# A two-layer graph network: the first layer's ring of gathered rows doubled to 32, ten partial sums in PSUM added four quads later

### What is the reference?

```python
h = jnp.maximum(_layernorm(x, axis=-1), 0.0)
row, col = edge_index[0], edge_index[1]
w = edge_weight[:, None]
x_fwd = segment_sum(w * h[col, :128], row, num_segments=n) / clip(deg_row, 1.0)[:, None]
x_bwd = segment_sum(w * h[row, 128:], col, num_segments=n) / clip(deg_col, 1.0)[:, None]
x = x + concatenate([x_fwd, x_bwd], axis=-1)
h = jnp.maximum(_layernorm(x, axis=-1), 0.0)
# second layer: 8 attention heads, joined, then one output attention layer,
# each: segment_sum(exp(-leaky_relu(s_src[src] + s_dst[dst])) * h[dst], src)
x = x + _L1_gnn_ref(h, ..., edge_index)
```

### What was edited?

The first layer gets 32 row buffers, the second 16 in `scratch2`, whose column of ones VectorE writes after the last use of that space (`rows_made`). There are ten sums, two side by side in each of five banks (3 to 7), and the two sums of a quad share a bank. VectorE adds the sums of quad q - 4 after the one-hots of quad q, both of them once the whole quad has been multiplied, and the matmul waits for free sums once a quad. The one-hot ring stays at 16, and the second layer keeps its ring. `s_odd` and `s_node` move to the end of `scratch2`.

```diff
--- before.py
+++ after.py
@@ -40,6 +40,8 @@
 WIDEST = max(CUT[1], CHUNKS - CUT[1])
 SPREAD = 52
 RING = 2
+ROWS0 = 2 * SLOTS
+SUMS0 = 10
 FIELDS = 6 * P
 SLOT_W = BATCH * (FIELDS + WIDEST) // 2
 BLOCK = 5
@@ -102,7 +104,7 @@
         lo_i, tile_f, pos, pos_i = row_of(0).bitcast(I32), row_of(1), row_of(2), row_of(3).bitcast(I32)
         rank = row_of(4, 2 * COLS).rearrange("p (a c) -> p a c", a=2)
         mask_now = row_of(6).bitcast(BF16).rearrange("p (a c) -> p a c", a=2)
-        s_odd, s_node = row_of(4, WIDEST), row_of(5, WIDEST)
+        s_odd, s_node = scratch2[:, 5 * COLS:5 * COLS + WIDEST], scratch2[:, 6 * COLS:6 * COLS + WIDEST]
         iota_i = row_of(2, 512).bitcast(I32)
         stage = row_of(0, 2 * W1).rearrange("p (a c) -> p a c", a=2)
 
@@ -166,6 +168,17 @@
         rows_near = sb("rows_near", [P, SLOTS // 2, W1])
         rows_far = given[:, :, :].rearrange("p a c -> p (a c)")[:, 0:SLOTS // 2 * W1].rearrange("p (a c) -> p a c", c=W1)
         rows0 = rows_near[:, :, :].rearrange("p a c -> p (a c)")[:, 0:SLOTS * (HALF + 1)].rearrange("p (a c) -> p a c", c=HALF + 1)
+
+        more_rows0 = scratch2[:, 0:SLOTS * (HALF + 1)].rearrange("p (a c) -> p a c", c=HALF + 1)
+
+        def row0(n):
+
+            return (rows0 if n % ROWS0 < SLOTS else more_rows0)[:, n % SLOTS, :]
+
+        def sum0(g):
+
+            at = g % 2 * (HALF + 1)
+            return bank[3 + g % SUMS0 // 2][:, at:at + HALF + 1]
 
         chunk_rows = rows_near[:, :, :].rearrange("p a c -> p (a c)")[:, SLOTS * (HALF + 1):SLOTS * (HALF + 1) + BATCH * WIDEST // 2]
         oh_chunk = [a.bitcast(BF16).rearrange("p (j c) -> p j c", c=WIDEST) for a in (scratch[:, BATCH * FIELDS // 2:SLOT_W], chunk_rows)]
@@ -234,7 +247,8 @@
         tab_ab = sem("tab_ab")
         tab_1 = [sem(f"tab_1{i}") for i in range(2)]
         tab_2 = [sem(f"tab_2{i}") for i in range(2)]
-        gathered = [sem(f"gathered{i}") for i in range(SLOTS)]
+        gathered = [sem(f"gathered{i}") for i in range(ROWS0)]
+        rows_made = sem("rows_made")
         chunks_summed = sem("chunks_summed")
         oh_ready = {o: sem(f"oh_ready_{o}") for o in "SD12"}
         sum_ready = {o: sem(f"sum_ready_{o}") for o in "12"}
@@ -338,19 +352,22 @@
             nc.gpsimd.memset(xs[:, T - 1, :], 0.0).then_inc(pad_row, 1)
             nc.gpsimd.memset(work[:, :, C:HD], 0.0).then_inc(acc_zeroed, 1)
 
-            def gather(table, to, order, c):
+            def gather(table, to, order, c, landed):
 
                 nc.gpsimd.indirect_dma_start(
                     out=to, out_offset=None, in_=table[:, :],
                     in_offset=bass.IndirectOffsetOnAxis(ap=s_idx[order][:, c:c + 1], axis=0),
-                ).then_inc(gathered[c % SLOTS], 16)
+                ).then_inc(landed, 16)
 
             def gather_layer0(phase, order, table):
                 for c in range(CHUNKS):
                     if c in CUT:
                         pool.wait_ge(edges_sorted, phase * 2 + CUT.index(c) + 1)
-                    pool.wait_ge(chunks_summed, phase * CHUNKS + c + 1)
-                    gather(table, rows0[:, c % SLOTS, 0:HALF], order, c)
+                    n = phase * CHUNKS + c
+                    if n == SLOTS:
+                        pool.wait_ge(rows_made, 1)
+                    pool.wait_ge(chunks_summed, n + 1)
+                    gather(table, row0(n)[:, 0:HALF], order, c, gathered[n % ROWS0])
 
             def gather_layer1(o, table, width):
                 for c in range(CHUNKS):
@@ -358,7 +375,7 @@
                         pool.wait_ge(msg_ready[o], c + 1 - SLOTS)
                     elif c >= SLOTS:
                         pool.wait_ge(sum_ready[o], (c - SLOTS) // GP + 1)
-                    gather(table, row_slots(c % SLOTS, 1)[:, 0, 0:width], "S", c)
+                    gather(table, row_slots(c % SLOTS, 1)[:, 0, 0:width], "S", c, gathered[c % SLOTS])
 
 
             linked = [0]
@@ -445,9 +462,10 @@
             def scale_rows(o, phase, q):
 
                 for k in range(QUAD):
-                    c, slot = q * QUAD + k, (q * QUAD + k) % SLOTS
-                    act.wait_ge(gathered[slot], 16 * (phase * ROUNDS + c // SLOTS + 1))
-                    nc.scalar.activation(rows0[:, slot, 0:HALF], rows0[:, slot, 0:HALF], ACT.Copy,
+                    c = q * QUAD + k
+                    n = phase * CHUNKS + c
+                    act.wait_ge(gathered[n % ROWS0], 16 * (n // ROWS0 + 1))
+                    nc.scalar.activation(row0(n)[:, 0:HALF], row0(n)[:, 0:HALF], ACT.Copy,
                                          scale=s_w[o][:, c:c + 1]).then_inc(rows_scaled, 1)
 
             def normalise(t):
@@ -645,10 +663,10 @@
                 for k in range(QUAD):
                     c = q * QUAD + k
                     g, slot = c // GP, c % SLOTS
-                    if k % GP == 0:
-                        pe.wait_ge(sum_free[o], g + 1)
+                    if k == 0:
+                        pe.wait_ge(sum_free[o], g + QUAD // GP)
                     pe.wait_ge(rows_scaled, phase * CHUNKS + c + 1)
-                    nc.tensor.matmul(bank[4 + g % 4][:, 0:HALF + 1], oh[:, slot, :], rows0[:, slot, :],
+                    nc.tensor.matmul(sum0(g), oh[:, slot, :], row0(phase * CHUNKS + c),
                                      start=(k % GP == 0), stop=(k % GP == GP - 1)).then_inc(chunks_summed, 1)
 
             pe.wait_ge(w_evac, 1)
@@ -783,10 +801,10 @@
             v.tensor_scalar(ident[:, :], iota_f[:, 0:P], row_f[:, :], None, ALU.is_equal)
             link(v.tensor_scalar(before[:, :], iota_f[:, 0:P], row_f[:, :], None, ALU.is_gt))
             dve.sem_inc(consts_made, 1)
-            dve.sem_inc(chunks_summed, SLOTS)
+            dve.sem_inc(chunks_summed, ROWS0)
             dve.sem_inc(col_free, RING)
             for o in "SD":
-                dve.sem_inc(sum_free[o], 4)
+                dve.sem_inc(sum_free[o], SUMS0)
 
             def tile_statistics(t):
 
@@ -908,7 +926,8 @@
 
             def one_hots(o, phase, q):
 
-                dve.wait_ge(chunks_summed, phase * CHUNKS + q * QUAD + QUAD)
+                if phase or q >= SLOTS // QUAD:
+                    dve.wait_ge(chunks_summed, ROWS0 - SLOTS + phase * CHUNKS + q * QUAD + QUAD)
                 v.tensor_tensor(oh[:, q * QUAD % SLOTS:q * QUAD % SLOTS + QUAD, :],
                                 iota_f[:, 0:P].unsqueeze(1).to_broadcast([P, QUAD, P]),
                                 s_lo[o][:, q * QUAD:(q + 1) * QUAD].unsqueeze(2).to_broadcast([P, QUAD, P]),
@@ -923,27 +942,27 @@
 
                 for j in range(2):
                     g = q * 2 + j
-                    dve.wait_ge(chunks_summed, SLOTS + phase * CHUNKS + GP * (g + 1))
-                    add_group(o, acc[o], tiles[j], g, bank[4 + g % 4][:, 0:HALF + 1], 4)
+                    dve.wait_ge(chunks_summed, ROWS0 + phase * CHUNKS + QUAD * (q + 1))
+                    add_group(o, acc[o], tiles[j], g, sum0(g), SUMS0)
 
             def layer0(o, phase, between):
 
                 for q in range(QUADS):
-                    if q % 4 == 0:
-                        tiles = tile_numbers(mybir.EngineType.DVE, o, TILE_AT + 2 * q - 4, 8)
                     one_hots(o, phase, q)
-                    if q >= 2:
-                        add_sums(o, phase, q - 2, tiles[q % 4 * 2:q % 4 * 2 + 2])
+                    if q >= 4:
+                        if q % 4 == 0:
+                            tiles = tile_numbers(mybir.EngineType.DVE, o, TILE_AT + 2 * q - 8, 8)
+                        add_sums(o, phase, q - 4, tiles[q % 4 * 2:q % 4 * 2 + 2])
                     part, po, h, b = part_beside(phase, q)
                     if b is not None:
                         place_batch(part, po, h, b)
                         if b == BATCHES - 1:
                             merge(part, po, h)
                     between(q)
-                tiles = tile_numbers(mybir.EngineType.DVE, o, TILE_AT + GROUPS - 4, 4)
-                for j in range(2):
-                    add_sums(o, phase, QUADS - 2 + j, tiles[2 * j:2 * j + 2])
-                dve.wait_ge(sum_free[o], GROUPS + 4)
+                tiles = tile_numbers(mybir.EngineType.DVE, o, TILE_AT + GROUPS - 8, 8)
+                for j in range(4):
+                    add_sums(o, phase, QUADS - 4 + j, tiles[2 * j:2 * j + 2])
+                dve.wait_ge(sum_free[o], GROUPS + SUMS0)
 
             def degrees(o):
 
@@ -990,6 +1009,7 @@
                 place_batch(0, "S", 0, b)
             merge(0, "S", 0)
             chunks_and_lanes("D", 1, None)
+            v.memset(more_rows0[:, :, HALF:HALF + 1], 1.0).then_inc(rows_made, 1)
 
             dve.wait_ge(acc_zeroed, 1)
             dve.wait_ge(pe_chain, 1)
@@ -1044,7 +1064,7 @@
                     dve.wait_ge(ssrc_ready[o], q + 1)
                     for k in range(QUAD):
                         b = u % UNROLL * QUAD + k
```

(2 more changed lines are left out.)

### Where does the old version spend its time?

The page is one execution under the profiler, slowest core; times in us unless marked ns, Lnnn a source line. Parts: engine busy times, 40 slices in busy tenths (PEclk is TensorE's granted clock), DMA queues, the critical chain, the costliest instruction groups (busy, mean ns, idle before and its releaser), DMA issues.

```text
span 3215.3 us, 46915 instructions
## 1 busy us (share of the span) xinstructions
PE 2513.7 (78%) x15622; PEld 1990.1 (62%) x15622; DVE 2192.2 (68%) x4437; ACT 1576.0 (49%) x4505; POOL 2070.6 (64%) x2003
## 2 busy tenths in 40 slices
PE   1777789878887898955657899999993888888882
PEld 1777688868886788843333555555552676666761
DVE  9999888868886888832224488887879634444437
ACT  0454466656664666633322354545444555555544
POOL 1010377777777777777771477777765577777772
PEclk7999899989988899955557899999996978887885
DMA  2001011111114211122241477777770133333353
GB/s 61 1 1 42 22 46 44 45 47 46 46 46 44 49 45 45 45 66 51 53 47 50 147 207 208 206 205 207 206 187 13 55 106 106 106 106 105 105 98 57
DMA packets 114115, 271.02 MB, mean 84 GB/s; under 512 B 33519, under 2 KB 50646, under 8 KB 113878
## 3 DMA queue, kind: packets, MB, share of 16 engines
q0 software_dynamic: 89088, 245.53, 30.7%
q1 hardware_dynamic: 24790, 22.50, 2.2%
HBM read 251.48 MB, written 16.42 MB: 83 GB/s over the span
## 4 chain that ended last, share of the span: by engine, by line
PE 31%; POOL 19%; DVE 19%; DMA 15%; issue 8%; ACT 7%; DVEq 1%; ACTq 0%
POOL rows_near L343 13%; PE bank L637 10%; POOL given L343 6%; PE bank L722 5%; DMA rows_near<-table_b,s_idx_D 4%; DMA rows_near<-table,s_idx_S 4%; PE bank L651 4%; PE bank L638 3%; PE bank L639 3%; DMA given<-table,s_idx_S 3%; DMA rows_near<-table_a,s_idx_S 3%; PE bank L682 2%; ACT scratch L513 2%; PE bank L700 2%; DVE scratch L829 2%
## 5 line engine op out<-in xcount | busy, mean ns | idle before, releaser
L343 POOL DMA_INDIRECT rows_near<-table_a,s_idx_S x464 | 537.3, 1158 | 227.6 <-issue 113.7
L920 DVE TENSOR_TENSOR work<-work,bank 128x129 f32 (+2 forms) x928 | 390.5, 421 | 362.3 <-PE bank L651 277.8
L343 POOL DMA_INDIRECT rows_near<-table_b,s_idx_D x464 | 499.4, 1076 | 141.4 <-issue 111.2
L651 PE MATMUL bank<-rows_near,oh 128*128 128x129 f32 x1856 | 396.0, 347 | 201.9 <-ACT rows_near L450 151.3
L343 POOL DMA_INDIRECT rows_near<-table,s_idx_S x464 | 449.8, 969 | 156.4 <-issue 123.4
L343 POOL DMA_INDIRECT given<-table,s_idx_S x464 | 449.9, 970 | 141.4 <-issue 120.6
L637 PE MATMUL bank<-scratch 128*128 128x224 bf16 (+1 forms) x2520 | 403.9, 271 | 111.2 <-DVE scratch L895 78.0
L651 PEld LDWEIGHTS bank<-rows_near,oh 128*128 128x128 f32 x1856 | 302.9, 232 | 283.6 <-ACT rows_near L450 137.4
L637 PE MATMUL bank<-rows_near,sort_ring 128*128 128x224 bf16 (+1 forms) x2520 | 406.4, 272 | 67.7 <-ACT sort_ring L441 39.2
L722 PE MATMUL bank<-scratch,oh 128*128 128x512 f32 x928 | 425.7, 602 | 9.3 <-DVE scratch L1063 8.9
L526 ACT ACTIVATE e_att<-lrelu 128x32 f32<-128x32 f32 (+1 forms) x232 | 50.4, 217 | 605.1 <-DVE lrelu L1052 605.1
(11 more groups left out here) (184 smaller groups left out, 4724.8 us busy)
## 6 DMA issues: line engine op xcount, KB each, us to landing
rows_near<-table_a,s_idx_S POOLq DMA_INDIRECT x464, 2.7
rows_near<-table_b,s_idx_D POOLq DMA_INDIRECT x464, 2.6
rows_near<-table,s_idx_S POOLq DMA_INDIRECT x464, 3.5
given<-table,s_idx_S POOLq DMA_INDIRECT x464, 3.6
table<-scratch SPq DMA_DIRECT2D x25, 260.0 KB, 2.1
table<-scratch SPq DMA_DIRECT2D x25, 128.5 KB, 2.4
xs<-in_x SPq DMA_DIRECT2D x1, 3072.0 KB
out_x<-scratch SPq DMA_DIRECT2D x24, 128.0 KB, 1.7
```

Source lines behind the costliest of these rows:

```text
L343: nc.gpsimd.indirect_dma_start(out=to, out_offset=None, in_=table[:, :], in_offset=bass.IndirectOffsetOnAxis(ap=s_idx[order][:, c:c + 1], ...
L651: nc.tensor.matmul(bank[4 + g % 4][:, 0:HALF + 1], oh[:, slot, :], rows0[:, slot, :], start=(k % GP == 0), stop=(k % GP == GP - 1)).then_i ...
L920: v.tensor_add(a, a, psum).then_inc(sum_free[o], 1)
```

### How fast was the old version?

| | |
|---|---|
| time, median of 3 | 3214.36 us (3212.46 to 3401.07) |
| profiled execution, own time / span | 3217.17 us / 3215.3 us |
| TensorE matmul busy | 2513.7 us (78%) |
| TensorE weight load busy | 1990.1 us (62%) |
| VectorE busy | 2192.2 us (68%) |
| ScalarE busy | 1576.0 us (49%) |
| GpSimd busy | 2070.6 us (64%) |
| chain that ended last, by engine | PE 31%, POOL 19%, DVE 19%, DMA 15%, issue 8%, ACT 7% |

### What was predicted before the run?

GpSimd's 928 gathers were taken to bound the first layer, with nothing won from more buffers and a drain of 1 to 3 us added. The sum, 0 to +3 us, gave 3214 us, range 3190 to 3235.

### Did it help?

Run time stayed within half a per cent, up by 0.42%.

The changed kernel takes 3223.45 us (median of 9 runs, 3219.18 to 3228.71) against 3210.38 us for the kernel before beside it: ratio 1.0042, 95% interval [1.0031, 1.0053]. It is slower by 13 us. One execution of the kernel before, 3401.07 us, was in the slow state and does not enter the ratio. The profiled execution has a span of 3224.1 us, 8.8 us more than before.

The account below looks back on a forecast made before the run.

Parts of the forecast that it names:

- GpSimd sets the pace: First layer's gather stage, 364.6 to 1682.8 us: about 1036 us of gathers, 282 us of gaps, each at most 0.3 us.
- never waits for a row buffer: First layer's gathers: sixteen row buffers never hold GpSimd back, so thirty-two win nothing.
- shorter waits of VectorE would not release GpSimd: First layer: ten sums and a later addition take waits from VectorE and TensorE, but GpSimd gains nothing.
- The step that failed: First layer's gathers: VectorE's work is unchanged, so some 165 us of longer gathers beside it should stay, moved but not removed.
- the surcharge: First layer: extra gather time beside a busy VectorE, 928 x (1.12 - 0.94) = 165 us, to stay within some 10 us.
- The strongest way to slower: First layer: VectorE's bursts fall more densely on gathers, mean gather up 5%, 52 us, 3266 us; slower by over 2% 0.04.
- a later addition drains for 1 to 3 us longer: End of each phase: a drain of at most a few sums is added, 1 to 3 us.
- the later layers are untouched: Layers after the first: the change does not touch them.
- The sum of 0 to +3 us: Whole kernel: total expected change in time, with some 10 us either way for longer gathers beside VectorE.
- The 3214 us: Whole kernel: predicted time of the changed kernel, with chance 0.91 of lying within 2% of before.
- the range of 3190 to 3235 us: Whole kernel: predicted range of the changed kernel's time around 3214 us.

### Why was the prediction wrong?

**Main cause.** The change took away a pause of VectorE that was a side effect of another instruction. The register load of tile numbers ahead of the first one-hots, 0.62 us, moved to quad 4, so that the one-hots follow straight behind the small cast before them (1x232, from PSUM). The fourth of GpSimd's 928 gathers was then held while VectorE worked on without a gap: 12.52 us in place of 1.42 us. GpSimd sets the pace of the first layer, idle only for the 0.3 us between two gathers, and while it was held, TensorE, ScalarE and then VectorE ran dry. By the 59th gather the changed kernel was 10.5 us behind (95.4 against 84.9 us from the first gather's start). That is most of the 14.5 us by which the first layer's gathers took longer in the profiled pair, from the first to the 928th (1332.8 against 1318.3 us). Of the measured loss of 13 us (3223.45 against 3210.38 us) the timed runs put some 6 to 12 us down to the hold, an estimate from the ratio with it, 1.0042, and the two without it, 1.0023 and 1.0004.

**How it was shown.** With the change whole and one wait of 0.03 us put ahead of the first one-hots, no gather was held, the time from the first to the 928th gather fell to 1321.4 us and the ratio to before was 1.0023 [1.0008, 1.0037]; with a wait behind each of the first four one-hots it was 1321.8 us and 1.0004 [0.9988, 1.0019]. Only the second is clear of the changed kernel by its ratio, 1.0042 [1.0031, 1.0053]. A wait of 0.08 us right behind the cast left no hold either (1320.3 us). Two measurements that kept the hold gave 1.0040 [1.0019, 1.0061] (a load whose pause did not come about) and 1.0046 [1.0028, 1.0063] (sixteen buffers). Taking the pause out of the kernel before made a hold there, 6.91 us, up to that kernel's next addition and pause, and a ratio of 1.0018 [1.0003, 1.0033].

**Point by point.**

- That GpSimd sets the pace between the first and the last gather and never waits for a row buffer was right. Its gaps stayed 0.3 us and 282.6 us in sum, and with sixteen buffers in place of thirty-two the changed kernel kept both its gaps and its time. The doubled ring is worth nothing here.
- That shorter waits of VectorE would not release GpSimd was right. They were hardly shortened either: the wait for TensorE ahead of the additions fell from 277.8 to 60.3 us, that ahead of the one-hots rose from 2.7 to 204.0 us, since their ring was left at sixteen.
- The step that failed: VectorE's work is the same after the change, so the surcharge on the gathers beside it, some 165 us, should stay, moved about but not removed. The work was indeed the same (VectorE was busy 925.0 us before and 924.7 us after, up to the last gather), but the surcharge depends on how its instructions follow each other and where a gather starts among them. The gathers' busy time rose from 1036.7 to 1051.1 us. 11.1 us of these 14.4 are the one held gather (12.52 - 1.42).
- The strongest way to slower, VectorE's bursts falling more densely on all gathers for 52 us, was of the right kind and not the right one. A dense run alone does not hold a gather: behind the one wait of 0.03 us VectorE worked 12.5 us without a gap, and the gathers beside it took 0.94 to 1.17 us. In the changed kernel itself a second gap-free run of 12.5 us, at the start of the second phase, held none (1.02 to 1.75 us).
- That a later addition drains for 1 to 3 us longer and that the later layers are untouched was right: from the last gather to the last addition it took 15.3 us, 14.1 us before, and from the second layer's first gather to the end 1410.1 us, 1410.6 us before.
- The sum of 0 to +3 us left out that the diff moves a register load. It stands in the diff in plain sight, in the loop over the quads, and the prediction does not mention it. The 3214 us were 9 us short, and more is hidden by luck: they were counted from 3214.36 us, while the kernel before took 3210.38 us beside the change, so the change itself cost 13 us where 0 to 3 were forecast. That the time lies within the range of 3190 to 3235 us is owed to the width of the range, not to the mechanism.

**What stays open.** Each trace is of one execution. Without the hold the time from the first to the 928th gather is still 2.0 to 3.5 us above that of before in all three kernels that avoid it. Beside the sorting the delay grows to 6 to 8 us at the 600th gather and then shrinks again; no run varies what makes it. Of the two timed, one is clear of the kernel before, and the other is not.

In the profiled pair the delay of 14.2 us at the last gather of the first layer had shrunk to 9.3 us at the first gather of the second (1813.9 against 1804.6 us). What lies between is TensorE's work on the second layer's table, and it went by the granted clock: 121.8 us at 0.78 before, 116.9 us at 0.82 after, and only 109.7 and 110.8 us, both at 0.87, in the two other kernels with the hold of 12.53 us. These two had lost 15.1 and 13.8 us up to the last gather, and their profiled executions were yet among their fastest. So what the hold costs in the end can't be read from one profile; that is why the 6 to 12 us above come from the timed runs.

And why a hold begins is not shown. In every kernel with a pause between the cast and the fourth gather there was no hold, be it right behind the cast or only behind the first one-hots, and taking the pause away made one; but the pauses also shifted the gather against the one-hots. All four held gathers started 0.17 or 0.18 us into the second of the first two one-hots, and none that passed started there. Such a start is not enough by itself: elsewhere in the traces eleven gathers started 0.15 to 0.20 us into one-hots and took 1.30 to 1.36 us. Whether it is needed besides the missing pause, no run varies.

The Trainium skill, page "SBUF — State Buffer", section "Who interferes with whom", says of VectorE in a two-port mode that it contends with GpSimd for a shared pair of ports, and that "Whoever issues first gets the shared pair for the whole instruction". By the same section of the Trainium skill `tensor_tensor` has no such mode, but with both inputs in SBUF it contends with GpSimd's reads. The traces fit this: gathers that started during one-hots, whose two inputs lie in SBUF, mostly ended only 0.81 to 0.83 us after them, and gathers that started during the additions, which have one input in PSUM, took 0.94 to 0.96 us. They differ on how long one instruction shuts GpSimd out: the hold of 12.52 us outlasted over a dozen of VectorE's instructions, none longer than 1.4 us. That ports are the cause is not shown by a run here.

### What carries over to other kernels?

Where GpSimd's indirect gathers set the pace, look in the trace at its longest single instruction, not only at its mean and its waits: the loss sat inside one gather's busy time, and every list of waits was clean. When a change drops or moves a register load or a wait on the engine beside it, count that as a change of that engine's rhythm; waits of VectorE for its own last instruction cost 0.03 to 0.08 us, and in the three kernels that had them no gather was held. Do not take one profiled pair for the price either: here a later stretch, at another granted clock, gave back 5 to 12 us of 14. And before deepening a ring, see whether its producer ever waits for it: here the longest wait for a row buffer was 0.3 us, the bare gap between two gathers.

### What did the hardware show that was not expected?

- A gather of GpSimd was held for 12.52, 12.53, 12.53 and 6.91 us, in each case until 0.6 to 0.8 us after VectorE had gone idle, and until 0.82 to 0.83 us after the last one-hots. The gather in its place took 0.94 to 1.45 us in the kernels where VectorE had paused, for 0.03 to 0.62 us, between the cast of 1x232 from PSUM and the gather.
- The tail of 0.82 us is that of any gather that meets one-hots. In the eight traces 195 first-layer gathers that were not held started 0.05 to 0.55 us into one-hots, and each ended 0.81 to 0.83 us after these. So they took from 1.46 us down to 0.97 us, the later they started. A held gather ended in the same way, but behind the last one-hots of the run and not behind the one it met. Beside the additions of a sum, which take one input from PSUM, 1390 gathers started, and none took over 0.96 us.
- The gathers behind a hold give some of it back. After the hold of 6.91 us, 5.5 us were missing at the fifth gather, 4.4 us at the 59th and 2.2 us at the 928th. The four gathers right behind it took 0.94 us each, while VectorE stood idle for 3.76 us; the rest of the way back is not traced.
- Gathers beside VectorE's sorting come in a few lengths only. Of 928 in the kernel before, 494 took 0.9 us, 264 took 1.2 us and 97 took 1.7 to 1.9 us, rounded to 0.1 us, though nearly all of VectorE's instructions there are tensor_tensor. Which length it is goes by the instruction that the gather meets and by where it starts in it: of all that started in one of the three multiplications of 128x1280 in a row (0.82 us each), none took less than 1.15 or more than 1.17 us.
